# Checking page numbers once in a loop instead of before every batch's value loads

### What is the reference?

```python
q = _rope(_rmsnorm(x @ Wq.T), pos); k = ...; v = x @ Wv.T
kc = k_cache[block_table].reshape(bsz, L, HK, D)      # 16 pages of 32 rows
vc = v_cache[block_table].reshape(bsz, L, HK, D)
k_all = jnp.concatenate([kc, k], axis=1)
v_all = jnp.concatenate([vc, v], axis=1)
scores = jnp.einsum('bqhd,bkhd->bhqk', q, k_all) * SCALE
scores = jnp.where(valid, scores, -1e+30)
probs = jax.nn.softmax(scores, axis=-1)
o = jnp.einsum('bhqk,bkhd->bqhd', probs, v_all)
return o.reshape(bsz, seqlen, HQ * D) @ Wo.T
```

### What was edited?

In the encoder, after the first two weight loads, SyncE runs a loop over all 32 batches that reads the sixteen numbers of each and asserts that every one lies between 0 and 63. The load for each batch later on reads the sixteen numbers with one instruction and asserts nothing. Weight loads 2 and 3 now stand behind the loop. The text that GpSimd gives as its reason for having no assertions of its own is the other edit; it changes no instruction.

```diff
-            for n in range(3):
+            for n in range(2):
                 load_weights(n)
 
-
-            load_weights(3)
+            def checked_page_numbers(b):
+                nc.values_load_multi_w_load_instructions(table[0:1, ds(NPP * b, NPP)], engines=(SP,), min_val=0, max_val=PAGES - 1)
+
+            sp.wait_ge(s_ids, 32)
+            with sp.Fori(0, B) as b:
+                checked_page_numbers(b)
+
+            for n in range(2, 4):
+                load_weights(n)
...
             def page_numbers(b):
-                return nc.values_load_multi_w_load_instructions(table[0:1, ds(NPP * b, NPP)], engines=(SP,),
-                                                                min_val=0, max_val=PAGES - 1)[1]
+                return nc.values_load_multi_w_load_instructions(
+                    table[0:1, ds(NPP * b, NPP)], engines=(SP,), min_val=0, max_val=PAGES - 1,
+                    skip_runtime_bounds_check_because="all of them are checked once while the weights load")[1]
```

More of the change, by code:

```diff
@@ L605, in page_row @@
                     table[0:1, ds(NPP * b + n, count)], engines=(mybir.EngineType.Pool,), min_val=0, max_val=PAGES - 1,
-                    skip_runtime_bounds_check_because="SP checks the same numbers before it loads the value pages")[1]
+                    skip_runtime_bounds_check_because="SP checks all of them once while the weights load")[1]
             def copy_page(b, par, n, page=None):
```

### What did one profiled run look like?

How to read it: one execution, slowest core, us unless ns; L and a number is a source line. 1 busy time by engine, 2 the same in 40 slices (tenths; PEclk the granted TensorE clock), 3 DMA queues, 4 the chain that set the end, 5 groups by cost and what they waited for, 6 DMA issues and landing times.

```text
span 1453.3 us, 32905 instructions
## 1 busy us (share of the span) xinstructions
PE 1246.3 (86%) x9582; PEld 801.2 (55%) x9582; DVE 1018.2 (70%) x1872; ACT 725.1 (50%) x1348; POOL 743.7 (51%) x1118
## 2 busy tenths in 40 slices
PE   1773747788899999998899899999999997999995
PEld 0442324244345566666677777777777776444442
DVE  7649687699549799987677777777777775433236
ACT  2235142333344455437677677777777775333123
POOL 4724030355227798877677677777777772000020
PEclk9986758899899999999999999999999999999997
DMA  7100000232775666337677777777676766946001
GB/s 195 39 0 0 0 0 0 70 119 87 233 239 165 175 188 199 112 101 189 187 190 192 193 200 200 191 200 198 187 197 196 198 184 197 316 134 180 1 1 58
DMA packets 152635, 207.53 MB, mean 143 GB/s; under 512 B 16257, under 2 KB 106625, under 8 KB 152322
## 3 DMA queue, kind: packets, MB, share of 16 engines
q1 hardware_dynamic: 133458, 180.86, 44.7%
q10 hardware_dynamic: 19120, 25.96, 5.7%
HBM read 154.33 MB, written 52.43 MB: 142 GB/s over the span
## 4 chain that ended last, share of the span: by engine, by line
PE 42%; SPq 22%; DVE 14%; issue 13%; DMA 3%; ACT 2%; POOL 2%; ACTq 1%; POOLq 1%; DVEq 0%
PE psum L1573 13%; PE psum L1760 12%; SPq L473 11%; SPq L439 6%; SPq L481 3%; PE psum L1681 3%; PE psum L1638 2%; PE psum L1710 2%; DVE cacc L1130 2%; PE psum L1695 2%; PE psum L1459 1%; DMA kring<-k_s 1%; PE psum L1563 1%; PE psum L1478 1%; DVE ab L1232 1%
## 5 line engine op out<-in xcount | busy, mean ns | idle before, releaser
L1321 DVE CUSTOM_DVE_ANT_0 prob<-psum,mask,nrow 128x544 f32<-128x544 f32 x256 | 199.4, 779 | 131.4 <-PE psum L1683 128.0
L645 POOL TENSOR_SCALAR prob<-prob,ri 128x544 f32<-128x544 f32 x256 | 184.8, 722 | 147.1 <-DVE ri L1328 137.9
L1681 PE MATMUL psum<-kring,q 128*128 128x512 f16 x768 | 223.3, 381 | 23.6 <-DMA kring<-k_s 21.4
L921 ACT ACTIVATE phi<-psum 128x512 f16<-128x512 f32 (+1 forms) x256 | 166.3, 650 | 127.8 <-PE psum L1695 127.6
L1573 PE MATMUL psum<-x,w 128*128 128x512 f16 x960 | 227.1, 388 | 1.4 <-DVE vo L1272 1.4
L1710 PE MATMUL psum<-phi,vring 128*128 128x128 f16 x2048 | 206.7, 219 | 15.5 <-DMA vnew<-vn_s 10.0
L1334 DVE TENSOR_TENSOR plo<-psum,phi 128x512 f16<-128x512 f32 (+1 forms) x256 | 193.6, 757 | 13.1 <-ACT phi L921 4.7
L913 ACT ACTIVATE prob<-prob,mx 128x544 f32<-128x544 f32 x256 | 191.7, 749 | 7.6 <-DVE mx L1321 1.1
L610 POOL COPY kring<-KT 128x256 f32 x512 | 189.7, 403 | 11.1 <-issue 3.6
L1710 PE MATMUL psum<-plo,vring 128*128 128x128 f16 x1024 | 184.6, 219 | 0.0
L1710 PEld LDWEIGHTS psum<-phi,vring 128*128 128x128 f16 x2048 | 167.7, 98 | 20.9 <-ACT phi L921 13.4
(11 more groups left out here) (266 smaller groups left out, 2206.6 us busy)
## 6 DMA issues: line engine op xcount, KB each, us to landing
vring<-vc_s SPq DMA_DIRECT2D x512, 128.0 KB, 3.0
q_s<-stage SPq DMA_DIRECT2D x16, 1024.0 KB, 5.7
o_s<-oring SPq DMA_DIRECT2D x32, 512.0 KB, 4.1
q<-q_s SPq DMA_DIRECT2D x31, 512.0 KB, 3.3
oland<-o_s SPq DMA_DIRECT2D x8, 1792.0 KB, 11.9
KT<-in_vc ACTq DMA_DIRECT2D x32, 256.0 KB, 2.9
vc_s<-KT ACTq DMA_DIRECT2D x32, 256.0 KB, 3.2
wland<-in_wqT SPq DMA_DIRECT2D x8, 1024.0 KB, 8.6
```

Source lines behind the costliest of these rows:

```text
L645: pool.tensor_scalar(prob[:, slot, :], prob[:, slot, :], ri[:, slot:slot + 1], PSCALE, ALU.mult, ALU.mult).then_inc(s_pn, 1)
L921: act.activation(phi[:, half, LC * u:LC * u + LC + P * u], turned(u), ACT.Copy).then_inc(s_ph, 1)
L1321: dve.tensor_tensor_reduce(out=prob[:, slot, :], in0=score(k), in1=mask[:, k // 8 % 2, :], scale=nrow[:, k // 8 % 2, group(k):group(k) + 1 ...
L1681: pe.matmul(s[:, 0:LC].rearrange("p (a c) -> p a c", c=S), lhsT=q, rhs=kring16[:, par, 0:NPP, l, S * g:S * g + S], start=m == 0, stop=m == 2)
```

### How fast was the old version?

| | us |
|---|---|
| median of 3 runs | 1459.25 (1454.27 to 1461.55) |
| the profiled execution | 1455.13, its span 1453.3 |
| PE busy in the span | 1246.3 (86%) |
| DVE, ACT, POOL busy | 1018.2, 725.1, 743.7 |
| chain that ended last, SyncE's queue (SPq) | 22%: L473 11%, L439 6%, L481 3% |
| SPq L416, weight loads 0 and 1 issued | at 28.1 |
| SPq L416, weight loads 2 and 3 issued | from 263.7 |
| store of batch 0 (SPq L486) and of batch 29 issued | 681.93 and 1196.51 |
| granted TensorE clock, 667 to 699 and 930 to 1187 us | 1.00 and 1.00 |

### What happened to the run time?

New time over old: 0.9689, so faster.

The changed kernel takes 1411.6 us (median of 4 runs, 1409.74 to 1414.73) against 1456.76 us for the kernel before (4 runs): a ratio of 0.9689, 95% interval 0.9653 to 0.9725, 45 us less. The forecast was 1428 us with a range of 1416 to 1444, so the direction was right and the gain half as large again as foretold.

What follows compares the result with a forecast made beforehand. SyncE was taken to pace the attention, with TensorE pacing after the change. From 1459.25 us about 31 came off for TensorE's waits for transfers, with nothing for the loop or end stage: 1428 us, range 1416 to 1444.

Steps and rivals of the forecast that it cites:

- What bounds the attention: Attention stage: SyncE sets the pace, 17.02 us a turn; TensorE pays, waiting 21.4 us for keys and 10.0 for new values.
- What of SyncE's work matters: SyncE's turn in the attention: the 4.31 us of assertions lengthen it and stand between the store and the values.
- How much the turn shrinks: SyncE in the attention: 17.02-4.31 = 12.7 us a batch after the change, so TensorE paces.
- The size of the gain: Whole kernel: about 31 us off 1459.25 us, from TensorE's waits for transfers in the attention.
- 39 us: Attention: at 4.07 us a pair, the value matmuls of all 128 pairs would end near 1185.5 us, 39 us earlier.
- 31.4 us: Attention: TensorE's waits for transfers add up to 31.4 us, taken as the nearer bound of the gain.
- The one turn that the forecast quoted: SyncE in the attention: numbers read from 862.31 us, the next turn's at 879.33, a period of 17.02 us.
- The 5 us held back for turns whose values come late: Attention: values ready 15 to 16 us after the store, wanted about 17 us after; 5 us left for turns with slow issues.
- The loop in the encoder costs nothing: Encoder: about 176 us on SyncE after 28 us, over before 263.7 us, where it waited for buffers anyway: nothing.

### Why the direction was right and the size was not

**The main cause.** SyncE issued everything for a batch and needed 17.0 to 19.8 us for it, with no wait that the profile names; TensorE needs 16.27 us for a batch. Without the sixteen assertions SyncE needs about 14 us (16.27 less the 2.2 us that it waits in a turn on average), and TensorE sets the pace: its 128 pairs of the attention take 515.1 us from first to last value matmul instead of 557.5. With the assertions put back and all else as changed, the kernel took 1456.4 us again (one run), against 1411.6 changed and 1456.8 before.

**What bounds the attention.** The forecast said SyncE, with TensorE paying for it, and that is right. SyncE's waits in the attention show it best: none before, 60.7 us in 28 turns after.

**What of SyncE's work matters.** The forecast took the gain from the length of the whole turn, and added that the assertions stood between the store and the value loads. The length of the turn is what counts: with all assertions kept but moved ahead of the store, 0.19 us lay between store and first value page and the kernel still took 1456.3 us, since the turn was as long (17.68 us).

**How much the turn shrinks.** The forecast took all 4.31 us between the load and the first value page off a turn of 17.02 us, 12.7 us. Measured is 17.02-3.30 = 13.7 us for such a turn, and about 14 us on average: the stretch from the store to the first value page went from 5.41 to 2.11 us, as the load of sixteen numbers now took 1.8 us where it mostly took 0.97 us before. A miss of 1.0 us without effect, as both lie below 16.27 us.

**The size of the gain** is the step that failed. The forecast had two bounds: 39 us, from TensorE's undisturbed pace of 4.07 us a pair, and 31.4 us, the sum of TensorE's waits for keys and new values. It took the smaller as nearer, and it was the wrong one: the attention gave back 42.4 us. TensorE's idle time there fell by 33.8 us (37.3 to 3.4): the waits for transfers from 31.4 to 1.2 us, and those on ScalarE and VectorE from 4.9 to 1.7 us, which the forecast had left out. That these followed from late transfers is likely and not shown. Its busy time fell by 8.6 us with the same 6206 matmuls, because the profile shortens a wait: the matmul ahead of it is booked to its end. Two matmuls before at a wait, and two in a stream (the bracket is the idle time that is named):

```profile
863.70 0.22 PE L1713 MATMUL psum<-plo,vnew 128*128 128x128 f16 x1
864.61 0.39 PE L1681 MATMUL psum<-kring,q 128*128 128x512 f16 x1 [0.69 <-DMA kring<-k_s]
...
876.77 0.22 PE L1713 MATMUL psum<-plo,vnew 128*128 128x128 f16 x1
876.82 0.38 PE L1681 MATMUL psum<-kring,q 128*128 128x512 f16 x1
```

In the stream the next matmul starts 0.05 us after the first one; at the wait it is 0.91 us, 0.86 us more, of which 0.69 us is named. Over the 46 waits of the attention before, about 0.17 us each makes 8 us of the 8.6. 33.8+8.6 = 42.4 us.

The pace was the right measure: the stores of batches 0 and 29 were 1196.51-681.93 = 514.6 us apart, 17.74 us a batch, and (17.74-16.27) x 29 = 42.6 us. The 39 us came out 3.4 us short because it gave all pairs 4.07 us. In the changed kernel 123 of the 127 steps from pair to pair do take 4.07 us, but the last three take 2.98, 2.55 and 3.44 us, as no score matmuls are left to stand between them: 3.2 us less than three times 4.07. They were about as short before (2.65, 2.55, 3.43). The one turn that the forecast quoted, 17.02 us, was among the shortest; in others the load of the numbers alone took 2.2 us. Of the 16.4 us by which the forecast time was missed, 11 are this step, and 3.4 are that it started from a median of 1459.25 us, while the profiled run before took 1455.13 and the one after 1410.88 (median 1411.6); the rest is below.

**The 5 us held back for turns whose values come late** were not needed, and the sum of the forecast does not hold them either: it takes off the whole 31 us. In the changed kernel hardly any turn is late (1.2 us of waits for transfers in all). With eight assertions put back in a short form, 1.0 us more between store and first value page, the attention took 515.7 us; with eight in their old form, 1.4 to 1.7 us more, 516.1 us.

**The loop in the encoder costs nothing**, said the forecast, and that is right. It ran from 35 to 214 us, while SyncE had nothing to do until 264 us; without it the kernel took 1414.1 us (1412.05 to 1417.12), no different from 1411.6.

**What the forecast did not have.** At the end of the attention SyncE issued the load of the first outputs for the output projection only at 1213.58 us; it landed 12.2 us later, at 1225.8, after the last value matmul, and the chain before ran through it:

```profile
1213.58 12.20 DMA oland<-o_s
1225.78 0.02 issue
1225.80 1.92 ACT o L946
1227.72 0.02 issue
1227.74 2.30 DVE o L1374
1230.05 0.14 issue
1230.18 9.83 PE psum L1760 x34
```

In the changed kernel it is issued at 1170.38 us, 14 us ahead of the last value matmul, and the output projection begins 3.1 us behind that matmul instead of 5.7: 2.6 us. The output projection itself took 168.5 us instead of 170.9, at a granted clock of 1.00 instead of 0.99; from first to last start it was 170.5 us before and 168.1 after, and with four assertions put back, where the attention was as fast as after, 169.6, so part of this is scatter. The forecast had put both at nothing. These small gains are about undone by the attention's later start in the profiled run (2.7 us), which does not come from the loop: without it the projections started later still, at 286.3 us.

**What stays open.** That a turn longer than TensorE's 16.27 us is what costs time was met only well beyond it, with all sixteen assertions (17.0 us and more), and below it: with eight assertions and about 0.8 us left per turn (20.3 us in 26 waits) next to nothing is lost. No run lies just above. And why one load of sixteen numbers takes 1.8 us in one kernel and 0.97 us in the other was not found out; with eight assertions of the short form right behind it it took 1.8 us as well, so that it has none behind it is not enough of a reason. Why some turns of the kernel before have a load of 2.2 us is open too.

### What carries over to other kernels?

A queue that issues many small transfers has a throughput of its own: add up a whole turn of it, register work included, and compare that with the pace of the compute engine where it is undisturbed. What lies over that pace, averaged over all turns and times their number, was the gain here, 42.6 us; moving the work within the turn gained nothing. The sum of the waits for transfers that the profile names on the engine that starves fell short of it, 31 us of 42.

### What did the runs show of the hardware?

The cost of an assertion depends on how it is written: 147 + 18 ns in two instructions with the load that asserts (4.31 us for sixteen with the gaps between them), 35 + 18 ns where it was asserted afterwards on the value (about 1.0 us for eight with the gaps).

SyncE's loads of numbers from SBUF: 4 numbers 0.30 us, 8 numbers 0.53, 12 numbers 0.75, 16 numbers 0.97 us, so about 0.08 us at the start and 0.056 us a number; but the single load of sixteen took 1.80 us in most turns of the changed kernel, and 2.2 us in some of before. Where one load of sixteen takes 1.80 us, two of eight took 1.05 us together. The two loads with four assertions:

```profile
L446 SPq TENSOR_LOAD <-table x32: 298/302/312, 429.1 to 1157.9; - x32
...
L448 SPq TENSOR_LOAD <-table x32: 746/750/1017, 430.5 to 1159.4; - x32
```

The Trainium skill, on the page DMA: Bandwidth & Descriptors, section Latency and other measured facts, gives a floor of about 600 ns for a `tensor_load`. This case's trace differs: 302 ns for four numbers. The measurement decides here.
